# Interleaving the downs of the last net: the order of the group products, of their readings and of GpSimd's additions

**Trace summary.** How to read it: one execution, slowest core, us unless ns; L and a number is a source line. 1 busy time by engine, 2 the same in 40 slices (tenths; PEclk the granted TensorE clock), 3 DMA queues, 4 the chain that set the end, 5 groups by cost and what they waited for, 6 DMA issues and landing times.

```text
span 620.3 us, 8120 instructions
## 1 busy us (share of the span) xinstructions
PE 613.6 (99%) x2958; PEld 500.4 (81%) x2958; DVE 446.0 (72%) x544; ACT 314.1 (51%) x416; POOL 242.7 (39%) x194
## 2 busy tenths in 40 slices
PE   8999999999999999999999999999999999999997
PEld 6787888788778878788878888888788888788885
DVE  4585564644458999876247888645879998999987
ACT  5675615344354444452013445333657886478860
POOL 3660020000000006861034576530004889948896
PEclk9999999999999999999999999999999999999999
DMA  8850022101013111411211201152222221322203
GB/s 257 196 142 27 25 85 91 52 19 45 21 55 88 35 34 58 148 60 60 68 39 64 64 5 59 43 104 69 81 85 86 76 77 38 102 69 82 68 0 136
DMA packets 24826, 45.19 MB, mean 73 GB/s; under 512 B 10132, under 2 KB 12404, under 8 KB 24724
## 3 DMA queue, kind: packets, MB, share of 16 engines
q1 hardware_dynamic: 22484, 40.97, 21.9%
q0 software_dynamic: 2016, 3.19, 2.0%
q10 hardware_dynamic: 288, 0.52, 0.2%
HBM read 40.74 MB, written 2.10 MB: 69 GB/s over the span
## 4 chain that ended last, share of the span: by engine, by line
PE 95%; DVE 2%; issue 1%; DMA 1%; SPq 0%; ACT 0%; DVEq 0%
PE ps_down L1998 7%; PE ps_down L1999 7%; PE ps_down L2000 7%; PE ps_up L1998 4%; PE ps_up L1999 4%; PE ps_up L2000 4%; PE ps_gate L2129 3%; PE ps_gate L2185 3%; PE ps_m L2185 3%; PE ps_gate L2186 3%; PE ps_m L2186 3%; PE ps_up L2185 3%; PE ps_down L2185 3%; PE ps_gate L2130 3%; PE ps_gate L2131 3%; PE ps_up L2186 3%
## 5 line engine op out<-in xcount | busy, mean ns | idle before, releaser
L866 POOL TENSOR_TENSOR act_lo<-up,act_hi 128x512 fp32r<-128x512 f32 x14 | 18.1, 1296 | 174.5 <-ACT act_hi L1165 174.5
L1998 PE MATMUL ps_down<-act_hi,w_hi 128*128 128x512 f32 x176 | 69.0, 392 | 0.0
L1999 PE MATMUL ps_down<-act_lo,w_hi 128*128 128x512 f32 x176 | 68.6, 390 | 0.0
L2000 PE MATMUL ps_down<-act_hi,w_lo 128*128 128x512 f32 x176 | 68.5, 389 | 0.0
L907 POOL TENSOR_TENSOR up_sum<-up_sum,up_more 128x1024 f32<-128x1024 f32 x14 | 33.7, 2407 | 62.5 <-DVE up_more L1541 62.5
L1406 DVE TENSOR_TENSOR w_lo<-w_raw,w_hi 128x512 fp32r<-128x512 f32 (+3 forms) x41 | 39.2, 955 | 15.2 <-ACT w_hi L979 10.7
L979 ACT ACTIVATE w_hi<-w_raw 128x1024 fp32r<-128x1024 f32 (+3 forms) x30 | 26.6, 885 | 45.2 <-PE ps_down L2000 18.2
L1541 DVE SCALAR_TENSOR_TENSOR gate_sum<-ps_up,s_group,gate_sum 128x1024 f32<-128x1024 f32 x28 | 35.8, 1280 | 4.0 <-PE ps_up L2186 4.0
L2000 PEld LDWEIGHTS ps_down<-act_hi,w_lo 128*128 128x128 f32 x176 | 33.0, 188 | 7.0
L1998 PEld LDWEIGHTS ps_down<-act_hi,w_hi 128*128 128x128 f32 x176 | 33.1, 188 | 6.7
L1999 PEld LDWEIGHTS ps_down<-act_lo,w_hi 128*128 128x128 f32 x176 | 33.1, 188 | 6.4
(11 more groups left out here) (319 smaller groups left out, 1802.3 us busy)
## 6 DMA issues: line engine op xcount, KB each, us to landing
w_int<-in_ffn_gu SPq DMA_DIRECT2D x14, 512.0 KB, 3.6
w_raw<-in_cond_gu SPq DMA_DIRECT2D x9, 512.0 KB, 5.2
w_raw<-in_ffn_gu SPq DMA_DIRECT2D x9, 512.0 KB, 3.5
w_raw<-in_ffn_dn SPq DMA_DIRECT2D x8, 448.0 KB, 3.2
w_int<-in_ffn_dn SPq DMA_DIRECT2D x8, 448.0 KB, 3.3
xp<-in_x SPq DMA_DIRECT2D x8, 256.0 KB, 5.0
w_raw_third<-in_ffn_gu SPq DMA_DIRECT2D x4, 512.0 KB, 3.6
xp<-in_x SPq DMA_DIRECT2D x1, 2048.0 KB, 10.7
```

The source lines that it names most:

```text
L1998: nc.tensor.matmul(ps[0:m, :], w_hi[0:r, s, cols], rhs_hi(k, r), start=start and n == 0, stop=False)
L1999: nc.tensor.matmul(ps[0:m, :], w_hi[0:r, s, cols], rhs_lo(k, r), start=False, stop=False)
L2000: last = nc.tensor.matmul(ps[0:m, :], w_lo[0:r, s, cols], rhs_hi(k, r), start=False, stop=stop and n == len(ks) - 1)
```

**Old kernel.**

- median of 3 runs: 622.2 us (621.35 to 623.1)
- the profiled execution: its own time, its span: 622.19 us, 620.3 us
- TensorE clock granted, mean: 0.998
- busy share of the span: PE, PE weight load, DVE, ACT, POOL: 99%, 81%, 72%, 51%, 39%
- chain that ended last: PE, DVE, issue, DMA: 95%, 2%, 1%, 1%

**Reference program.**

```python
def dequant(q, s, g=128):
    return (q.reshape(O, In // g, g).astype(s.dtype) * s[:, :, None]).reshape(O, In)
gate_score = silu(einsum('bsh,ih->bsi', x, Wg))         # I = 1792, H = 512
intermediate = gate_score * einsum('bsh,ih->bsi', x, Wu)
out = x + einsum('bsi,hi->bsh', intermediate, Wd)       # the "downs"
```

**Patch.** The order of the group products, of VectorE's readings and of GpSimd's additions in both parts of the downs is altered. The product (0, k=5) now stands between (2, 0) and (2, 1), and (1, 5) between (2, 1) and (2, 2); (0, 6) and (1, 6) keep their places. In o = 2 the products k = 3 and 4 change places. GpSimd adds `down_more` of o = 0 before that of o = 2. No instruction is added or removed; the engine that reads each group is the same.

| | order of (o, k) after (1, 4) |
|---|---|
| before | (2,0) (2,1) (2,2) (0,5) (1,5) (0,6) (1,6) (2,3) (2,4) (2,5) (2,6) |
| after | (2,0) (0,5) (2,1) (1,5) (2,2) (0,6) (1,6) (2,4) (2,3) (2,5) (2,6) |
| read by, before | a v a v v v v v v v v |
| read by, after | a v v v a v v v v v v |

```diff
-MORE_ORDER = (2, 0, 1, 3)
+MORE_ORDER = (0, 2, 1, 3)
...
-        for o, ks in ((0, range(5)), (1, range(5)), (2, range(3)), (0, (5,)), (1, (5,)), (0, (6,)), (1, (6,)), (2, range(3, 7)), (3, range(7))):
+        for o, ks in ((0, range(5)), (1, range(5)), (2, (0,)), (0, (5,)), (2, (1,)), (1, (5,)), (2, (2,)), (0, (6,)), (1, (6,)), (2, (4, 3, 5, 6)),
+                      (3, range(7))):
...
                 unit_lo(ACT_TILES * (part + 1) - 1)
+                more_sum(part, 0)
                 more_sum(part, 2)
-                for o in range(2):
-                    more_sum(part, o)
-                    rest_sum(part, o)
+                rest_sum(part, 0)
+                more_sum(part, 1)
+                rest_sum(part, 1)
                 rest_sum(part, 2)
...
             def group_down_next(n, part, o):
 
-                if o == 2:
-                    dve.wait_ge(more_added, more_count(part, o))
-                else:
-                    dve.wait_ge(act_read, group_of[n, "d", 2].ea)
+                dve.wait_ge(act_read, group_of[n, "d", 2].ea)
                 added(group_of[n, "d", 3], more_of(part, o)).then_inc(dve_read, 1)
                 dve.wait_ge(dve_read, group_of[n, "d", 1].ev)
                 added(group_of[n, "d", 4], down_sum[:, (HK * part + o) % 3, :]).then_inc(dve_read, 1)
+
+            def group_down_third(n, part):
+
+                dve.wait_ge(dve_read, group_of[n, "d", 1].ev)
+                added(group_of[n, "d", 4], down_sum[:, (HK * part + 2) % 3, :]).then_inc(dve_read, 1)
+                dve.wait_ge(more_added, more_count(part, 2))
+                added(group_of[n, "d", 3], more_of(part, 2)).then_inc(dve_read, 1)
...
+                group_down_more(n, part, 0)
                 group_down(n + 2, part, 2)
-                for o in range(2):
-                    group_down_more(n + o, part, o)
+                group_down_more(n + 1, part, 1)
                 for o in range(2):
                     group_down_end(n + o, part, o)
-                for o in range(2, HK - part):
-                    if o > 2:
-                        group_down(n + o, part, o)
-                    group_down_next(n + o, part, o)
-                    group_down_more(n + o, part, o)
-                    group_down_end(n + o, part, o)
+                group_down_third(n + 2, part)
+                group_down_more(n + 2, part, 2)
+                group_down_end(n + 2, part, 2)
+                if part == 0:
+                    group_down(n + 3, part, 3)
+                    group_down_next(n + 3, part, 3)
+                    group_down_more(n + 3, part, 3)
+                    group_down_end(n + 3, part, 3)
```

**Effect.** The kernel needs nearly the same time, 0.17% less.

The change made the kernel a little faster, within the bound of 0.3% that counts as no change: 621.24 us against 622.2 us (medians of 21 executions each), a ratio of 0.9983 with a 95% interval of 0.9976 to 0.9989. That is 0.96 us less.

The account below looks back on a forecast made before the run. TensorE was taken to bound the kernel, except where VectorE reads many groups in a row; 0.25 to 0.45 us less per part, 0.5 to 0.9 for both, gave an expected 621.6 us, between 620.8 and 622.5.

Parts of the forecast that it names:

- VectorE holds TensorE in the downs, and idle time ahead of its run can be won back: In both parts, VectorE's eight successive readings leave TensorE without free PSUM tiles; closing earlier idle time saves 0.25 to 0.45 us per part.
- The costs of the new order: In VectorE's readings and TensorE's slots, delays of 0.15, 0.05, about 0.1 and a stall of about 0.2 us reduce the gain.
- The first reading that is not yet ready: The sixth group of the first tile is ready for VectorE only at 521.2, losing 0.15 us.
- a stall of TensorE for the activations that GpSimd finishes late: Sixth group moved to TensorE's slot at 519.8; GpSimd finishes its low part only at 519.9, a stall of about 0.2 us.
- The pause ahead of the seventh group: In VectorE's readings, a further pause of 0.05 us follows the wait for the sixth group.
- The two readings in a row on one sum: VectorE's reading k=5 now follows k=3 on the same sum, costing about 0.1 us: a reading lasts 1.28, not 1.19.
- the 0.8 that were there to be won: From 519.87, nine more VectorE readings without a pause would start the last at 530.6 instead of 531.38, 0.8 us earlier.
- GpSimd's addition for the third tile is ready about a microsecond ahead of its reading: Reordering GpSimd's additions blocks nothing: the third tile's sum should be ready about a microsecond before its reading.
- The tail moves up with TensorE: At the program's end, the tail moves up with TensorE, since its last products directly precede the last additions.
- GpSimd's additions as something that only must not block: Reordering GpSimd's additions was claimed to block nothing; no gain in time was put on it.

**Why the prediction was right in its range and wrong about the end.**

The forecast was 621.6 us, 0.25 to 0.45 us less in each part of the downs; 621.24 us were measured against 622.2.

**Main cause.** The kernel ends 5.2 to 5.3 us after GpSimd's last addition: 5.0 us until the drain on GpSimd's queue is over and 0.2 to 0.3 for the closing signals, in all eight kernels traced. Counted from VectorE's first reading in the downs, the change brings that addition forward by 0.80 us (614.40 - 512.49 against 615.04 - 512.33) and the end of the span by 0.86, and the time fell by 0.96 us (0.7 to 1.5 by the interval of the ratio). Of the 0.80, 0.29 come from part 0, where VectorE's earlier readings shorten TensorE's stall and all of part 1 begins earlier; 0.51 come from part 1, where GpSimd's idle time ahead of its unbroken chain of additions falls from 0.97 to 0.42 us. With the change in part 1 alone the time fell by 0.61 us and the span by 0.58; part 0 brings the remaining 0.28 of the span. These positions come from one trace of each kernel.

**VectorE holds TensorE in the downs, and idle time ahead of its run can be won back: right.** The prediction said that the sixth groups, moved up, would let the last reading of the run begin 0.25 to 0.45 us earlier in each part. It measured 0.31 in part 0, and TensorE's last half group came 0.29 us earlier in part 1. That the run of readings holds TensorE is shown by two cuts in the kernel before: half of one reading left out inside the run moved TensorE's last matmul by 1.06 us, half of one just ahead of the run by 0.02.

**The costs of the new order: right in kind and nearly in size.** The first reading that is not yet ready, put at 0.15 us, and a stall of TensorE for the activations that GpSimd finishes late, put at up to 0.2, measured 0.26 together: the reading starts 1.45 us behind the one before it and not 1.19. TensorE lost only about 0.1 us at that place. The pause ahead of the seventh group, put at 0.05, measured 0.07 (1.26 against 1.19). The two readings in a row on one sum, put at 0.1, measured 0.12 (1.31 against 1.19). Together that is 0.45 us off the 0.8 that were there to be won, which leaves 0.35; 0.31 came. The prediction's own sum has a slip: 0.8 less 0.15, 0.05 and 0.1 is 0.5 and not 0.45, which would have made the range 0.3 to 0.5; the 0.31 lies in either.

**GpSimd's addition for the third tile is ready about a microsecond ahead of its reading: right.** It ended at 527.76, and the reading began at 528.72.

**The tail moves up with TensorE: wrong.** This is the step that failed. I took the last products and the additions directly behind them for the end, since the chain of waits ended there. That chain leaves out the drain in GpSimd's queue. With one reading inside VectorE's run cut to half in each part, TensorE's and VectorE's last instructions came more than a microsecond earlier and SyncE had seen all stores land at 617.6, 2.1 us ahead of the end of GpSimd's drain, while the time stayed where it was (622.42 against 622.32 us). With only GpSimd's last addition of 1.29 us left out, the span fell by 1.25 us in the trace, and the median by 0.99, though the interval of that ratio does not exclude no change. So part 1 pays by GpSimd's chain, 0.51 us, and not by TensorE's stall, 0.29; the total of 0.80 lies within the forecast sum of 0.5 to 0.9 by luck, because the two effects happen to have one sign and a like size, not because the step was sound.

**GpSimd's additions as something that only must not block: too little.** In part 1 the gain is that these additions start earlier, and it needs both their new order and the interleaving of the products. With the interleaving alone, GpSimd's additions and the products k = 3 and 4 in their old order, GpSimd waited 2.93 us for ScalarE's reading (2,2), which the interleaving moves back, and the kernel took 625.06 us against 622.32 us. With the new order of additions and of k = 3 and 4, but without the interleaving, it waited 2.10 us for VectorE's reading (0,5), which only the interleaving moves up, and the kernel took 624.14 us. Together the wait is 0.42 us. The wait is not all of either loss: up to GpSimd's last addition the interleaving alone lost 3.06 us, of which 1.96 are the longer wait and 0.72 a later start of GpSimd's work in part 1, since part 0 suffers in the same way.

**VectorE and GpSimd at the very end.** VectorE's sum of two SBUF tiles took 1.65 us before and 1.44 after while GpSimd was adding:

```profile
613.94 1.65 DVE L1608 TENSOR_TENSOR xp<-xp,down_sum 128x512 f32<-128x512 f32 x1
```

```profile
613.52 1.44 DVE L1614 TENSOR_TENSOR xp<-xp,down_sum 128x512 f32<-128x512 f32 x1
```

It took 0.69 us where GpSimd's last addition was left out; where VectorE came first, GpSimd's addition took 1.73 instead of 1.29 us. The Trainium skill, page "SBUF — State Buffer", section "Who interferes with whom", says that a `tensor_tensor` with both inputs in SBUF contends with GpSimd's reads, and that the order of issue decides who is blocked; the traces agree, in both directions. In the kernel before, VectorE's sum ended 0.55 us after GpSimd's last addition (615.59 against 615.04) and so cost the end nothing, as the drain ended later still; in the run with the cut reading inside VectorE's run the overlap cost GpSimd 0.44 us and gave back most of what part 0 had won.

**Left open.** What the 5.0 us of the drain consist of was not tried, nor whether they shrink when GpSimd's last work is of another kind. The swap of the products k = 3 and 4 in the third tile was never tried without GpSimd's new order, so what it is worth by itself is not shown.

**What to carry to other kernels.**

Look at what ends the span, not only at the chain of waits: compare the ends of the drains on each queue in the closing instructions with the span, and count back from the last. Here the engine that does the last additions and has a long drain behind them was the critical one, at 39% busy beside a TensorE at 99%. When products are moved, move the additions that wait for their readings too, and check what each of them will then wait for: here the halves of the change lost about 3 and 2 us by themselves, and only both together gained one.

**What the hardware showed beyond expectation.**

The drain on GpSimd's queue ended 5.0 us after its last addition in each of the eight traces, whether that addition (128x512) took 1.29 or 1.73 us. The drains of ScalarE's queue took 0.15 or 0.16 us, and those of VectorE's queue ended within 0.1 us of VectorE's last addition (before the change at 616.3, the addition at 616.25). The Trainium skill, page "VectorE: DVE Perf Modes", section "The DRAIN you can't avoid", speaks of drains of about 12 ns on all five engines at the start and end of a program; SyncE's 7 ns here is of that size, GpSimd's 5.0 us behind its last work is not, and the measurement decides.
